# Attention of a small vision transformer: centred weights, splits on Pool, and eight even slots per pair

## What was changed

The layer's mean is taken out of the weights once per layer (`w - mean of its rows`, after scaling with the layer norm's weight), so that tokens are only multiplied by their reciprocal deviation; the layer norm's bias goes into the biases, the values' bias by way of the projection into the output's. Pool multiplies the tokens, splits queries and keys and the row maxima into their three parts, and its program is written out for all pairs without a loop. ScalarE copies queries, keys and values out of PSUM. The maxima are turned as bfloat16 parts, in one matmul. Each body on TensorE has eight slots; a slot takes a unit of transposed scores, then a unit of scores, and then other work. `yT` has four buffers, `oT`, `neg_max` and the rows of maxima two. The diff, cut (removed lines stand in the kernel above):

```diff
+                nc.tensor.matmul(mean[:, 0:3 * D], g.all_mean[:], q_k_v, start=True, stop=True).then_inc(s["w_mean"], 1)
+                nc.tensor.matmul(mean[:, 512:512 + 2 * D], g.all_mean[:], w1, start=True, stop=True).then_inc(s["w_mean"], 1)
...
+                nc.vector.tensor_scalar(q_k_v, q_k_v, g.ln1_w, None, ALU.mult).then_inc(s["w_scale"], 1)
+                nc.vector.tensor_scalar(w1, w1, g.ln2_w, None, ALU.mult).then_inc(s["w_scale"], 1)
+                nc.vector.tensor_tensor(q_k_v, q_k_v, mean[:, 0:3 * D], ALU.subtract).then_inc(s["w_centre"], 1)
+                nc.vector.tensor_tensor(w1, w1, mean[:, 512:512 + 2 * D], ALU.subtract).then_inc(s["w_centre"], 1)
+                nc.vector.tensor_tensor(g.bp, g.bp, bias[0:TC, 128:256], ALU.add).then_inc(s["w_cols"], 1)
...
+                for i in range(-6, 4 if looped else PAIRS + 2):
+                with eng.Fori(1, 6) as j:
...
+                def body(i, p, even, live):
+                    now, nxt, then, last = live(0), live(1), live(2), live(-1)
+                    def slot(j):
+                        if now:
+                            scores_t(i, p, even, j)
+                        if j < 3 and nxt:
+                            scores(i + 1, p + 1, even, 5 + j)
+                        if j >= 3 and then:
+                            scores(i + 2, p + 2, even, j - 3)
+                    slot(0)
+                    if last:
+                        pv(i - 1, p - 1, 1, 1)
+                    slot(1)
+                    if last:
+                        oT_turn(i - 1, 0)
+                    if live(-2):
+                        wait(pe, s["oT"], 2 * (i - 1))
+                        wait(pe, s["k_f"], upto(i + 5))
+                        peeled(i, ("v_aug", upto(i + 3)), ("q_f", upto(i + 4)))
+                        for t in range(4):
+                            mm = nc.tensor.matmul(M0[0:TC, t * D:(t + 1) * D], oT[p % 2][:, t * TC:(t + 1) * TC], g.wp,
+                                                  start=True, stop=True)
+                        mm.then_inc(s["proj"], 1)
+                    slot(2)
                     if now:
...
+                        pv(i, p, 0, 0)
+                    if live(5):
+                        wait(pe, s["xn"], i + 6)
+                        wait(pe, s["max_copied"], i + 1)
+                        peeled(i, ("yT", i + 5))
+                        for t in range(4):
+                            mm = nc.tensor.transpose(M2[:, t * TC:(t + 1) * TC], xn[:, t, :], g.ident[0:TC, 0:TC])
                         mm.then_inc(s["turned"], 1)
...
+                    slot(3)
                     if last:
                         o_turn(i - 1, 1)
+                    if live(4):
+                        wait(pe, s["h_done"], i - 1)
+                        peeled(i, ("k_f", i + 5), ("v_aug", upto(i + 3)))
+                        nc.tensor.matmul(M0[:, 0:PW], g.wq, yT[p][:], start=True, stop=True).then_inc(s["q"], 1)
+                    slot(4)
+                    if nxt:
+                        wait(pe, s["max_split"], 4 * (i + 2))
+                        wait(pe, s["yT"], upto(i + 6))
+                        peeled(i, ("max_copied", i + 1))
+                        nc.tensor.matmul(M2[0:96, 0:TC], max_parts[:].rearrange("p k n -> p (k n)"), ident[:],
+                                         start=True, stop=True).then_inc(s["max_turned"], 1)
                     if now:
...
+                        pv(i, p, 0, 1)
+                    slot(5)
                     if last:
                         oT_turn(i - 1, 1)
...
+                    if live(3):
+                        wait(pe, s["q_f"], upto(i + 5))
+                        peeled(i, ("h_done", i - 1), ("k_f", upto(i + 5)))
+                        for t in range(4):
+                            mm = nc.tensor.matmul(M0[0:TC, t * D:(t + 1) * D], yT[(p + 3) % 4][:, t * TC:(t + 1) * TC], g.wv,
                                                   start=True, stop=True)
                         mm.then_inc(s["v"], 1)
...
+                    slot(6)
                     if now:
                         pv(i, p, 1, 0)
...
+                    slot(7)
+                    if now:
                         o_turn(i, 0)
...
+                    if live(5):
+                        wait(pe, s["yT"], i + 6)
+                        wait(pe, s["v_aug"], i + 4)
+                        peeled(i, ("q_f", i + 5), ("k_f", i + 5))
+                        nc.tensor.matmul(M0[:, 0:PW], g.wk, yT[(p + 1) % 4][:], start=True, stop=True).then_inc(s["k"], 1)
                 steps(body)(pe)
             @block.scalar
...
+                        nc.scalar.activation(q_k[:, 1, :], M0[:, 0:PW], ACT.Identity, bias=g.bk).then_inc(s["k_f"], 1)
+                        nc.scalar.activation(yT[(p + 1) % 4][:], M2[:, 0:PW], ACT.Copy).then_inc(s["yT"], 1)
+                        nc.scalar.activation(q_k[:, 0, :], M0[:, 0:PW], ACT.Identity, bias=g.bq).then_inc(s["q_f"], 1)
+                        nc.scalar.activation(v_aug[(p + 3) % 4][:, :, :, 0:HD],
+                                             M0[0:TC, :].rearrange("p (t h e) -> p t h e", t=4, e=HD),
...
+                def body(i, p, even, live):
+                    if live(5):
+                        wait(pool, s["aggr"], i + 6)
                         nc.gpsimd.tensor_tensor(ve[:], mv[:, :, 1], g.eps[0:TC, 0:1].to_broadcast([TC, 4]),
                                                 ALU.add).then_inc(s["var_eps"], 1)
...
+                        wait(pool, s["var_eps"], i + 6)
+                        wait(pool, s["xn"], i + 5)
                         nc.gpsimd.tensor_tensor(rstd[:], ve[:], g.neg_half[0:TC, 0:1].to_broadcast([TC, 4]),
                                                 ALU.pow).then_inc(s["rstd"], 1)
...
+                        wait(pool, s["rstd"], i + 6)
+                        wait(pool, s["turned"], i + 5)
+                        nc.gpsimd.tensor_tensor(xn[:], g.h[0:TC, bass.ds((i + 5) * 4, 4), :],
+                                                rstd[:].unsqueeze(2).to_broadcast([TC, 4, D]),
+                                                ALU.mult).then_inc(s["xn"], 1)
+                    if live(1):
+                        n, big = 4 * (i + 1), neg_max[(p + 1) % 2]
+                        wait(pool, s["row_max"], 8 * (i + 2))
+                        wait(pool, s["max_turned"], i + 1)
+                        nc.gpsimd.tensor_copy(max_parts[:, 0, :], big[:]).then_inc(s["max_split"], 1)
+                        wait(pool, s["max_split"], n + 1)
+                        nc.gpsimd.tensor_tensor(max_res[:], big[:], max_parts[:, 0, :], ALU.subtract).then_inc(s["max_split"], 1)
+                        wait(pool, s["max_split"], n + 2)
+                        nc.gpsimd.tensor_copy(max_parts[:, 1, :], max_res[:]).then_inc(s["max_split"], 1)
+                        wait(pool, s["max_split"], n + 3)
+                        nc.gpsimd.tensor_tensor(max_parts[:, 2, :], max_res[:], max_parts[:, 1, :],
+                                                ALU.subtract).then_inc(s["max_split"], 1)
                     if live(4):
...
                         wait(pool, s["xn"], i + 5)
                         hp = g.h[0:TC, bass.ds((i + 4) * 4, 4), :]
                         nc.gpsimd.tensor_tensor(hp, hp, g.bp.unsqueeze(1).to_broadcast([TC, 4, D]),
                                                 ALU.add).then_inc(s["h_bias"], 1)
...
+                        wait(pool, s["k_f"], i + 5)
+                        wait(pool, s["q_f"], i + 5)
+                        wait(pool, s["part_wr"], 96 * (i + 4))
+                        nc.gpsimd.tensor_copy(parts[:, 0, :, :], q_k[:]).then_inc(s["hi"], 1)
+                        wait(pool, s["hi"], i + 5)
+                        nc.gpsimd.tensor_tensor(q_k[:], q_k[:], parts[:, 0, :, :], ALU.subtract).then_inc(s["res"], 1)
+                        wait(pool, s["res"], i + 5)
+                        nc.gpsimd.tensor_copy(parts[:, 1, :, :], q_k[:]).then_inc(s["mid"], 1)
+                        wait(pool, s["mid"], i + 5)
+                        nc.gpsimd.tensor_tensor(parts[:, 2, :, :], q_k[:], parts[:, 1, :, :], ALU.subtract).then_inc(s["lo"], 1)
+                steps(body, looped=False)(pool)
...
+                def body(i, p, even, live):
+                    nxt, then, last = live(1), live(2), live(-1)
+                    def bn(t0):
+                        for t in (t0, t0 + 1):
+                            op = nc.vector.bn_stats(stats[:, t, :], g.h[0:TC, bass.ds((i + 6) * 4 + t, 1), :]
+                                                    .rearrange("p o d -> p (o d)"))
+                        op.then_inc(s["stats"], 1)
                     if nxt:
...
+                        row_max(i + 1, p + 1, 5)
+                    if last:
+                        o_norm(i - 1, 0)
+                    if nxt:
+                        row_max(i + 1, p + 1, 6)
```

(127 more changed lines are left out.)

213 lines of the change are left out of this document (68 added, 145 removed).

## The computation

```python
def layernorm(x, w, b):
    mu = jnp.mean(x, axis=-1, keepdims=True)
    var = jnp.mean(jnp.square(x - mu), axis=-1, keepdims=True)
    return (x - mu) * jax.lax.rsqrt(var + EPS) * w + b
...
for i in range(DEPTH):
    y = layernorm(h, ln1_w[i], ln1_b[i])
    qkv = (y @ qkv_w[i] + qkv_b[i]).reshape(B, NTOK, 3, HEADS, hd)
    qkv = qkv.transpose(2, 0, 3, 1, 4)
    q, k, v = (qkv[0], qkv[1], qkv[2])
    attn = jax.nn.softmax(jnp.einsum('bhnd,bhmd->bhnm', q, k) * scale, axis=-1)
    o = jnp.einsum('bhnm,bhmd->bhnd', attn, v)
    o = o.transpose(0, 2, 1, 3).reshape(B, NTOK, DIM)
    h = h + (o @ proj_w[i] + proj_b[i])
    y = layernorm(h, ln2_w[i], ln2_b[i])
    y = jax.nn.gelu(y @ fc1_w[i] + fc1_b[i], approximate=False)
    h = h + (y @ fc2_w[i] + fc2_b[i])
```

## Baseline

| | before |
|---|---|
| time, median of 3 runs (lowest to highest) | 5173.65 us (5172.24 to 5180.15) |
| the profiled execution's own time, its span | 5158.09 us, 5156.3 us |
| TensorE matmul (PE) busy | 4016.1 us, 78% |
| VectorE (DVE) busy | 3192.7 us, 62% |
| ScalarE (ACT) busy | 2017.0 us, 39% |
| GpSimd (POOL) busy | 1581.0 us, 31% |
| granted clock of TensorE, mean | 0.875 |

### Its profile

One profiled execution on the slowest core, in us unless ns is written; L12 is line 12 of the kernel. 1 busy time (PEld: TensorE's weight loads), 2 busy tenths in 40 slices (PEclk: granted clock), 3 DMA queues, 4 the chain that ended last, 5 costly groups with the idle time before them and its releaser, 6 DMA issues. The chain is left out here.

```text
span 5156.3 us, 96498 instructions
## 1 busy us (share of the span) xinstructions
PE 4016.1 (78%) x30842; PEld 3007.8 (58%) x30842; DVE 3192.7 (62%) x8237; ACT 2017.0 (39%) x3340; POOL 1581.0 (31%) x1608
## 2 busy tenths in 40 slices
PE   9588888757888875788887678888778878797784
PEld 9566666535666654566665456666553346565563
DVE  1367776556777755677774567676557758797411
ACT  0045454424455542355454335444433334332231
POOL 0011111331122133111112311111245546426586
PEclk9788888978888888788888868888899999899887
DMA  7444444014444400444440044444100002223243
GB/s 226 115 87 86 86 86 86 1 21 87 86 88 88 87 10 20 84 88 87 86 86 15 7 86 87 86 86 86 30 11 25 23 21 65 55 34 92 48 64 36
DMA packets 455969, 341.19 MB, mean 66 GB/s; under 512 B 70659, under 2 KB 440171, under 8 KB 455595
## 3 DMA queue, kind: packets, MB, share of 16 engines
q1 hardware_dynamic: 413635, 314.83, 29.5%
q0 software_dynamic: 27136, 16.42, 2.4%
q10 hardware_dynamic: 15008, 7.51, 0.6%
HBM read 227.89 MB, written 109.29 MB: 65 GB/s over the span
## 5 line engine op out<-in xcount | busy, mean ns | idle before, releaser
L528 DVE TENSOR_REDUCE a_neg_max<-a_S 99x4 f32<-99x788 f32 x1024 | 997.1, 974 | 548.6 <-PE a_S L300 544.5
L442 ACT ACTIVATE a_probs<-a_St 99x792 f32<-99x792 f32 (+1 forms) x1024 | 849.4, 830 | 620.9 <-PE a_St L315 619.6
L300 PE MATMUL a_S<-a_k_st,a_q_st 96*99 96x197 bf16 x4096 | 636.3, 286 | 485.8 <-DVE a_neg_max L528 265.3
L300 PEld LDWEIGHTS a_S<-a_k_st,a_q_st 96*99 96x99 bf16 x4096 | 457.1, 147 | 567.8 <-DVE a_neg_max L528 315.0
L315 PE MATMUL a_St<-a_q_st,a_k_st 99*99 99x198 bf16 (+1 forms) x4096 | 607.4, 277 | 43.0 <-ACT a_probs L442 41.5
L498 POOL TENSOR_TENSOR a_ve<-a_mv,eps 99x4 f32<-99x4 f32 x128 | 25.9, 202 | 2001.2 <-DVE a_mv L589 2001.2
L315 PEld LDWEIGHTS a_St<-a_q_st,a_k_st 99*99 99x99 bf16 (+1 forms) x4096 | 463.7, 143 | 185.9 <-issue 118.0
L330 PE MATMUL a_O<-a_probs,a_v_aug 99*32 99x198 f32 (+1 forms) x8192 | 521.6, 372 | 0.2
L448 ACT ACTIVATE a_o_sb<-a_O 128x396 f32<-128x396 f32 x256 | 128.3, 501 | 571.0 <-PE a_O L330 570.5
L330 PEld LDWEIGHTS a_O<-a_probs,a_v_aug 99*32 99x32 f32 (+1 forms) x8192 | 261.7, 118 | 110.3 <-issue 19.7
L506 POOL TENSOR_TENSOR a_parts<-a_res,a_parts 128x792 bf16<-128x792 f32 x128 | 216.2, 1689 | 355.4 <-ACT a_parts L487 355.4
(11 more groups left out here) (246 smaller groups left out, 7576.7 us busy)
## 6 DMA issues: line engine op xcount, KB each, us to landing
xpatch<-in_x SPq DMA_DIRECT2D x64, 594.0 KB, 3.7
spill_q<-a_parts SPq DMA_DIRECT2D x384, 99.0 KB
spill_k<-a_parts SPq DMA_DIRECT2D x384, 99.0 KB
a_k_st<-spill_k SPq DMA_DIRECT2D x128, 297.0 KB, 4.2
a_q_st<-spill_q SPq DMA_DIRECT2D x128, 297.0 KB, 6.3
a_k_st<-spill_k SPq DMA_DIRECT2D x128, 198.0 KB, 4.7
a_q_st<-spill_q SPq DMA_DIRECT2D x128, 198.0 KB, 6.7
a_k_st<-spill_k SPq DMA_DIRECT2D x128, 99.0 KB, 5.0
```

The source lines that it names most:

```text
L300: mm = nc.tensor.matmul(S[0:TC, j // 2, j % 2 * TB:j % 2 * TB + NTOK], q_st[p][0:SPLIT, head, b * TB + c * TC:b * TB + (c + 1) * TC], k_st ...
L442: nc.scalar.activation(probs[0:keys, u % 4, :].rearrange("p (x t) -> p x t", x=2), St[0:keys, :, 0:2 * TB], ACT.Exp).then_inc(s["probs"], 1)
L528: nc.vector.tensor_reduce(out.rearrange("p (x y) -> p x y", x=2), S[0:TC, :, 0:2 * TB].rearrange("p x (y t) -> p x y t", y=2)[:, :, :, 0:N ...
```

## On the chip

The edit saved 13.8% of the run time.

The changed kernel takes 4458.88 us, median of 4 runs (4453.36 to 4461.92), against 5172.94 us; the ratio is 0.8617, 95% interval 0.8597 to 0.8637. The profiled execution took 4457.32 us, its span 4455.5 us.

The account below looks back on a forecast made before the run. VectorE's order was taken to bind attention, TensorE to be the limit afterwards. 5173 us, less 410 for 128 pairs, plus 60 for filling, draining and weight centring, less 10 for the MLP: about 4815 us, range 4660 to 4990 us.

Parts of the forecast that it names:

- The order on VectorE binds: Attention pairs: TensorE's next score block waits for VectorE's 0.97 us row maximum, queued behind normalisations; TensorE waits 1.69 us.
- The deeper pipeline: Layer ends: depth of six pairs for four lengthens filling and draining; with weight centring some 15 us a layer, 60 us.
- The MLP, priced at 10 us: MLP phases: the change gives perhaps 10 us back over the whole kernel.
- TensorE as the new limit, 15 us of work: Attention pairs after the change: TensorE keeps nearly all its work and should be the limit, 15 us plus handovers.
- About 18 us a pair: Attention period after the change: TensorE's 15 us plus handovers; 3.2 us less for each of 128 pairs, 410 us.
- the allowance of 3 us for handovers: Attention pairs: the handovers that take TensorE's 15 us of work to a period of about 18 us.
- The clock seldom at half: TensorE in attention: seldom at half clock after the change; before, it was 0.50 for 6.5 us after a gap.
- VectorE at 11.5 us, ScalarE at 10.5, Pool at 12 a pair: Engine work per attention pair after the change: VectorE down from 15.58 us, ScalarE about unchanged, Pool up from 4.17 us.
- The rival, Pool twice as slow with the row maxima behind it: Attention: Pool's copies and subtractions take twice 1.69 us, delaying row maxima; period about 22 us, time about 5340 us; slower 0.10.

## Review

### Why the prediction was wrong

The direction was right and the time 356 us too long; 4459 us lies below the range.

The main cause of the gain is that queries and keys are made one pair earlier. With that alone undone in the changed kernel the time was 5671.08 us, 1212 us more than the change's 4458.88 and above the 5172.94 us of before; TensorE waited 1051.5 us for the reloaded stacks. The 1212 us are more than the lead's share, as the way from the query matmul to the end of the split had grown from 5.5 to 8.8 us. The lead needs a second part, that VectorE's run of normalisations leaves its old place: in the kernel before, the earlier stacks alone brought 155 us, the normalisation on Pool alone cost 199 us, both together brought 525 us of the change's 714. The remaining 189 us are not taken apart.

- **"The order on VectorE binds": this step failed.** It was read from one wait of TensorE, 1.69 us, behind the normalisations. In the same trace 112 of 128 pairs waited for the stacks' DMA, and that wait, up to 2.98 us in the period read, ended a path from the query matmul through split, store and reload to the score unit that lets the next query matmul go: about 21 us, the period itself. With the normalisation moved to Pool, the mean not subtracted and the stacks made no earlier, the wait for VectorE fell from 265.3 to 34.6 us, the wait for the DMA rose from 219.3 to 579.7 us, and the kernel took 5371.9 us. By the step's own reasoning it would have gained. VectorE's order was one of two limits that lay close together: with the stacks made earlier and nothing else, TensorE waited 354.4 us for it and 9.9 us for the stacks, and the time fell by 155 us alone.
- **The deeper pipeline entered the sum only as a cost.** It was priced as longer filling and draining, 60 us with the weights. The gap from the last residual addition of an MLP to the first of the next attention did grow, from 122 or 123 to 136 to 139 us, and the first filling by 10 us: 54 us in all, with the centring of the weights. But the extra pair is what opened the loop. (The MLP, priced at 10 us, gave 22: its 32 residual additions span 131.0 us a layer instead of 136.5.)
- **TensorE as the new limit, 15 us of work: right. "About 18 us a pair" with handovers: the mis-sized term.** The work is 14.5 us, the idle time 0.6 us a pair, the period 15.2 us. Of the forecast 18 us, 2.8 us weren't there, and 128 x 2.8 = 358 us is about the whole miss; the allowance of 3 us for handovers was the term, and 0.7 us of it came. Nor was the work a floor: with the order within each slot exchanged it was 14.1 us.
- **"The clock seldom at half": right**; it was 1.00 over 240 us of attention, where it had been 0.87. By an estimate from busy times at either clock (17.8 us a pair at the mixed clock, 14.9 at full clock) that gave 2.9 us a pair, as much as the waits themselves, and had no term of its own in the sum.
- **VectorE at 11.5 us, ScalarE at 10.5, Pool at 12 a pair: near, all high.** They measured 10.8, 9.7 and 9.4 us; Pool's casts took 0.84 us where the 1.69 us of a subtraction was the bound. The largest single relief of VectorE wasn't needed in the new arrangement: with the normalisation put back on it in the changed kernel the time was 4459.84 us, the same. The four operations had been priced at 0.54 us each, a mean that held one slowed operation and three of about 0.34 us.
- **The rival, Pool twice as slow with the row maxima behind it, didn't come**: its subtractions took 1.69 us as before.
- **The order within a slot**, transposed scores first, had no term in the sum. With the two blocks exchanged the kernel took 4389.1 us, 70 us less.

### What to carry to other kernels

In a software pipeline, look for what released the first instruction of each repetition, in many of them; if it is a transfer, follow it back to the instruction that started it. A path that leads from one repetition to the next and ends in a wait nearly every time is a limit, however short that wait is (here 1.7 us a pair in the mean), and one more stage of lead can open it. Two limits that lie close hide each other: undoing one may bring little or even cost time (here 155 us and a loss of 199 alone, 525 us together), so price them together, and only then the engine that is left. An engine that was fed early needed hardly any allowance for handovers here: 0.6 us of a period of 15.2.

### What the hardware showed unexpectedly

A VectorE operation on SBUF took longer beside a running Pool operation and ended with it. Of the 512 normalisations in the kernel before the median is 335 ns and the longest 1711 ns, just over Pool's subtraction of 1687 ns; the mean of 540 ns in its row mixes the two cases. All 13 runs of four between 394 and 652 us began inside that subtraction and took 1.70 to 2.01 us, against 1.10 us beside an idle Pool; the profile shows this as a longer operation and not as a wait. The Trainium skill, SBUF — State Buffer, section "SBUF: two separate sides", states that VectorE's two-port operations and Pool share a pair of ports as an exclusive lock, held for the whole instruction of whichever starts first. By that rule the trace agrees, in the operation that began at 456.91 us and ended after 1174 ns, where Pool's subtraction ended at 458.00. That the operation is a two-port one, no run here shows.

The clock fell behind some gaps. In the changed kernel with its lead undone, after a wait of 8.50 us for a DMA it was 0.51 over 5.8 us in which TensorE was busy for 5.71 us, the same four score matmuls taking 0.89 us instead of 0.51. In the kernel before with the longer lead alone, two periods of about 21 us, at a mean clock of 0.84, and one of about 19 us, at 1.00, follow each other. Not every gap did it: in two of these periods TensorE waited 1.68 and 1.69 us for the same row maximum, and the four score matmuls behind it took 0.90 us at 529.38 and 0.54 us at 550.49.
